# The five engine queues of an attention loop in another order

### What does this kernel compute?

```python
h = _layernorm(x, axis=-1) * (1 + ca) + sa
x = x + ga * _L0_attn_ref(h, ...)
h = _layernorm(x, axis=-1) * (1 + cb) + sb
x = x + gb * _L0_ffn_ref(h, ...)

# attention: n = 16 heads of h = 64 channels, s = 512 tokens
q, k, v = jnp.einsum('bsx,xAnh->Abnsh', input, w)
q = q + q_bias[:, None, :]
a = jnp.einsum('bnqh,bnkh->bnqk', q, k) * h ** (-0.5)
emb = jnp.einsum('sf,fnh->nsh', sins, positional * FREQS ** (-0.5))
pos_scores = jnp.einsum('bnqh,nvh->bnqv', q, emb) * h ** (-0.5)
a = a + relative_causal(pos_scores)
a = jax.nn.softmax(jnp.where(mask, a, NEG_INF), axis=-1)
o = jnp.einsum('bnqk,bnkh->bqnh', a, v).reshape(b, s, n * h)
out = o @ (out_kernel * (fan_in * fan_out) ** (-0.25)) + out_bias
```

### Which lines change?

All five queues of the step get another order. On TensorE the step becomes a straight list: the queries of head 1 are projected behind the pair's own first score tile, the queries of head 0 and the keys of the next pair in the first half of the step. The TensorE transposes of head 0 move to the end of the step and those of head 1 to the next step; `weighted` of pair `j - 2` moves to the end of step `j`, `project_out` now treats pair `j - 3`. VectorE's and ScalarE's evacuations follow that order, with waits that keep operands from being overwritten while they are read. GpSimd divides head 1 of a pair one step later, in two halves of two tiles each. The two halves of the DMA round trip are issued apart: the write of pair `j - 1` and the read of pair `j - 2` in step `j`. Batch work moves one or two steps later. The last pair's transposed tiles go to other buffers. Cut to its core:

```diff
 # DMA issues
-            def move_quads(j, par, h):
+            def put_quads(j, h):
                 sp.wait_ge(s["tq"], 2 * j + h + 1)
                 wait(sp, f"got{h}", 64 * j)
                 sp.dma_start(moved[h], quads[:, :]).then_inc(s["put"], 16)
+            def get_quads(j, par, h):
                 sp.wait_ge(s["put"], 16 * (2 * j + h + 1))
...
+            def step(j, par, b, a):
+                if j > 1:
+                    get_quads(j - 2, par, 0)
+                    get_quads(j - 2, par, 1)
+                between(b, a)
+                if j > 0:
+                    put_quads(j - 1, 0)
+                    put_quads(j - 1, 1)
 # GpSimd
+                if j > 0:
+                    low_q(j, 1)
...
+                if j > 0:
+                    divide_high(j - 1, 1 - par, 1)
...
+                    divide_low(j - 1, 1 - par, 1)
...
+                    low_q(j + 1, 0)
...
+                divide_high(j, par, 0)
...
+                divide_low(j, par, 0)
 # ScalarE
             def evac_k(j, h, source=prb[0]):
                 act.wait_ge(s["kp"], j + 1)
+                if h:
+                    wait(act, "sc", 8 * j)
...
+                    evac_v(j + 3, prb[1], *V_OF[a - 1][1:])
...
+                    evac_pt(j - 2, 0)
...
+                    evac_o(j - 3)
                 high_q(j, 1)
...
                 for k in range(8):
                     exps(j, par, k)
...
+                    if j > 1 and k == 1:
+                        evac_pt(j - 2, 1)
+                    if after and k == (1 if before else 5):
+                        high_q(j + 1, 0)
+                    if after and k == (2 if before else 5):
+                        evac_k(j + 1, 0)
+                    if after and before and k == 5:
+                        evac_k(j + 1, 1)
 # TensorE
             def step(j, par, b, a, first, last):
...
+                scores(j, 0)
+                project_q(j, None if first and a < 5 else b, a, 1)
+                scores(j, 1)
...
+                    project_q(j + 1, n, m, 0)
+                scores(j, 2)
...
+                scores(j, 3)
...
+                    transposes(j - 2, par, 1)
...
+                    project_v(prb[1], *V_OF[a][1:])
+                if after:
+                    project_k(j + 1, n, m)
+                scores(j, 4)
+                scores(j, 5)
...
+                    project_out(j - 3, (a - 3) % PAIRS)
+                scores(j, 6)
+                scores(j, 7)
...
+                transposes(j - 1, 1 - par, 0)
+                if a == 3 and not last:
+                    turn_x(b + 1)
+                if j > 1:
+                    weighted(j - 2, par, 8 * ((j - 2) // 8) + 4 * ((j - 2) % 8 // 4) + 4)
 # VectorE
             def evac_q(j, a, h):
                 dve.wait_ge(s["qp"], 2 * j + h + 1)
+                if h == 0:
+                    wait(dve, "sc", 8 * j - 4)
...
                 for k in range(8):
-                    if k == 4 and before and after:
-                        evac_q(j + 1, (a + 1) % PAIRS, 0)
                     scores(j, par, k)
-                    if before and k == 1:
+                    if k == 0 and before:
+                        evac_q(j, a, 1)
+                    if k == 1 and j > 2:
+                        low_o(j - 3)
+                    if k == 1 and before and after:
+                        evac_q(j + 1, nxt, 0)
+                    if k == 3 and before:
+                        transpose_top(j - 1, 1 - par, 0)
+                    if k == 7 and before:
                         transpose_top(j - 1, 1 - par, 1)
...
+                    if k == 5 and before:
+                        if after:
+                            low_k(j + 1, 0)
+                        recip(j, par, 0)
...
                 recip(j, par, 1)
                 if after:
-                    evac_q(j + 1, (a + 1) % PAIRS, 1)
+                    low_k(j + 1, 1)
```

More of the change, by code:

```diff
@@ L392, in between @@
                     open_rows(12 + 4 * a, 16 + 4 * a)
-                if b > 0 and a == 1:
+                if b > 0 and a == 4:
                     store(b)
-                if b > 0 and a == 3:
+                if b > 0 and a == 5:
                     sp.wait_ge(s["lt"], b)
@@ L409, in turn @@
                 for a in range(PAIRS):
[L410 to L413, removed]
+                    step(8 * b + a, a % 2, b, a)
+            def step(j, par, b, a):
[6 more added lines that the diff above has]
+                    put_quads(j - 1, 1)
             batches(turn)
+            get_quads(NJ - 2, 0, 0)
+            get_quads(NJ - 2, 0, 1)
             sp.wait_ge(s["scat"], 64 * (B - 1))
@@ L531, in copy @@
                 half = n & 1
-                waits(gp, ("pch", 1), ("vhi", n + 1), ("vlo", n + 1))
+                waits(gp, ("pch", 1), ("vlo" if i else "vhi", n + 1))
                 there, here = ((hhi, vhi), (hlo, vlo))[i]
@@ L549, in modulate @@
                 p = b - 1
-                waits(gp, ("modb", 16 * B), ("xh", b))
+                waits(gp, ("modb", 16 * B), ("xh", b), ("scat", 64 * (b - 1)))
                 gp.tensor_tensor(row[:, :, 0:D], xh[:, :, :], one(modb, p, 1).to_broadcast([P, QT, D]), ALU.mult)\
@@ L587, in low_q, with divide @@
                 gp.tensor_tensor(qlo[:, h, :], qx[:, h, P:S], qhi[:, h, :], ALU.subtract).then_inc(s["ql"], 1)
-            def divide(j, par, h, *others):
-                waits(gp, ("pch", 1), ("rc", 2 * j + h + 1), *others)
-                for q in ORDER:
+            def divide(j, par, h, tiles, name):
+                waits(gp, ("pch", 1), ("rc", 2 * j + h + 1))
+                for q in tiles:
                     part = prob[:, par, h, QOFF[q]:QOFF[q] + P * (q + 1)]
@@ L595, in divide, with divide_high, divide_low @@
                                            ALU.mult, ALU.mult)
-                    if q == LOW:
-                        end.then_inc(s["nt"], 1)
-                end.then_inc(s["nm"], 1)
+                end.then_inc(s[name], 1)
+            def divide_high(j, par, h):
+                divide(j, par, h, (3, 2), "nt")
+            def divide_low(j, par, h):
+                divide(j, par, h, (1, 0), "nm")
             def turn(b, first, last):
                 for a in range(PAIRS):
[L602 to L649, removed]
@@ new lines, in turn, with step @@
+                    step(8 * b + a, a % 2, b, a, first, last)
+            def step(j, par, b, a, first, last):
+                end = last and a == PAIRS - 1
+                if j > 0:
+                    low_q(j, 1)
+                if first and a < 2:
+                    (split_wv, split_wo)[a]()
+                if first and a in (1, 2):
+                    copy(0, a - 1)
+                if first and a == 2:
+                    high_wq(4, PAIRS)
+                    high_wk(4, PAIRS)
+                    low_wk(4, PAIRS, "whp", 4)
+                if not first and not last and a == 2:
+                    normed1(b + 1)
+                if not first and a == 1:
+                    biased(b)
+                if j > 0:
+                    divide_high(j - 1, 1 - par, 1)
+                if not last and a == 4:
+                    copy(b + 1, 0)
+                if j > 0:
+                    divide_low(j - 1, 1 - par, 1)
+                if not first and a == 5:
+                    normed2(b)
+                if not end:
+                    low_q(j + 1, 0)
+                if last and a == PAIRS - 2:
+                    biased(B)
+                divide_high(j, par, 0)
+                if not last and a == 4:
+                    low(b + 1)
+                if not first and a == 5:
+                    modulate(b)
+                divide_low(j, par, 0)
+                if first and a == 2:
+                    low_wq(4, PAIRS, 0, "whp", 2)
+                    low_wq(4, PAIRS, 1, "whp", 3)
+                if not last and a == 1:
+                    root(0, b + 2)
+                if not first and a == 3:
+                    root(1, b)
+                if not last and a == 4:
+                    copy(b + 1, 1)
+                if not first and a == 6:
+                    gated(b)
+                if not first and a == 7:
+                    scatter(b, range(QT))
+                if end:
+                    gp.wait_ge(s["scat"], 64 * b)
@@ L795, in evac_pt @@
                 act.wait_ge(s["tr"], 2 * j + i + 1)
+                wait(act, "pv", j)
                 act.activation(pt[:, i, :], trb[0][:, 0:3 * P], ACT.Copy).then_inc(s["evB"], 1)
@@ L801, in evac_last @@
                 h, g = divmod(i, 3)
+                if h:
+                    act.wait_ge(s["put"], 16 * 2 * (NJ - 1))
                 act.activation(group_last(h, g), source[:, 0:GW[g]], ACT.Copy)\
@@ L856, in step @@
                 before, after = not (first and a == 0), not (last and a == PAIRS - 1)
+                if j > 1 and not (last and V_OF[a - 1][0] and a > 0):
+                    wait(act, "pv", j - 2)
```

(196 more changed lines are left out.)

30 lines of the change are left out of this document (6 added, 24 removed).

### What does the profiler show before the change?

One profiled execution on the slowest core, in us unless ns is written; L12 is line 12 of the kernel. 1 busy time (PEld: TensorE's weight loads), 2 busy tenths in 40 slices (PEclk: granted clock), 3 DMA queues, 4 the chain that ended last, 5 costly groups with the idle time before them and its releaser, 6 DMA issues. The chain is left out here.

```text
span 929.7 us, 17619 instructions
## 1 busy us (share of the span) xinstructions
PE 795.4 (86%) x5153; PEld 622.6 (67%) x5153; DVE 698.5 (75%) x2051; ACT 649.5 (70%) x1822; POOL 585.7 (63%) x863
## 2 busy tenths in 40 slices
PE   8888888978888888888887898888897888889986
PEld 5566666666666666666665676666675666667986
DVE  6777877777877787777877787787777787777554
ACT  6676777767776777767776777777776777664653
POOL 5745466756766677756685676666675656573455
PEclk9899999999999999999999999999999999999999
DMA  7445567565455555445444545445554544446761
GB/s 274 142 153 176 171 190 228 183 217 179 157 182 173 188 179 162 145 151 174 155 156 131 175 148 171 151 133 164 162 159 143 165 138 162 151 159 200 271 200 42
DMA packets 117793, 157.07 MB, mean 169 GB/s; under 512 B 13975, under 2 KB 93704, under 8 KB 117441
## 3 DMA queue, kind: packets, MB, share of 16 engines
q1 hardware_dynamic: 114336, 149.74, 50.5%
q0 software_dynamic: 3072, 5.94, 1.8%
q10 hardware_dynamic: 288, 0.26, 0.1%
HBM read 83.73 MB, written 74.63 MB: 170 GB/s over the span
## 5 line engine op out<-in xcount | busy, mean ns | idle before, releaser
L594 POOL TENSOR_SCALAR prob<-prob,rsum 128x512 f32<-128x512 f32 x508 | 261.5, 533 | 209.0 <-DVE rsum L1555 203.3
L789 ACT ACTIVATE prob<-srow,nmax 128x512 f32<-128x512 f32 (+3 forms) x512 | 285.3, 558 | 153.0 <-DVE nmax L1535 149.9
L1535 DVE CUSTOM_DVE_ANT_0 srow<-bank,consts 128x512 f32<-128x512 f32 (+3 forms) x512 | 244.3, 485 | 162.6 <-issue 159.7
L1086 PE MATMUL bank<-khi,qhi 128*128 128x512 f32 (+2 forms) x384 | 140.3, 365 | 115.2 <-DVE klo L1567 80.9
L1086 PEld LDWEIGHTS bank<-khi,qhi 128*128 128x128 f32 x384 | 73.7, 192 | 156.1 <-POOL qlo L587 89.2
L1543 DVE STREAM_TRANSPOSE quads<-prob 128x896 f32<-128x896 f32 x126 | 139.5, 1107 | 11.4 <-DMA moved<-quads 9.2
L587 POOL TENSOR_TENSOR qlo<-qx,qhi 128x384 fp32r<-128x384 f32 x127 | 127.4, 1003 | 16.7 <-ACT qhi L756 15.8
L1086 PE MATMUL bank<-khi,qlo 128*128 128x512 f32 (+2 forms) x384 | 134.7, 351 | 0.0
L1086 PE MATMUL bank<-klo,qhi 128*128 128x512 f32 (+2 forms) x384 | 134.0, 349 | 0.0
L789 ACT ACTIVATION_READ_ACCUMULATOR prob<-srow,nmax 128x1 f32 x512 | 96.7, 189 | 0.0
L1126 PE MATMUL bank<-top,v 128*64 128x256 f32 x756 | 95.0, 387 | 0.4 <-DMA top<-moved 0.4
(11 more groups left out here) (276 smaller groups left out, 1590.9 us busy)
## 6 DMA issues: line engine op xcount, KB each, us to landing
moved<-quads SPq DMA_DIRECT2D x126, 448.0 KB
top<-moved SPq DMA_DIRECT2D x504, 112.0 KB, 2.4
xbuf<-fill SPq DMA_DIRECT2D x32, 192.5 KB, 3.1
x<-xbuf SPq DMA_DIRECT2D x13, 385.0 KB
raw<-in_w SPq DMA_DIRECT2D x16, 256.0 KB
prob<-in_w SPq DMA_DIRECT2D x16, 256.0 KB
h2T<-in_xt SPq DMA_DIRECT2D x8, 256.0 KB, 3.0
out<-row SPq DMA_DIRECT2D x8, 256.0 KB, 2.7
```

Source lines behind the costliest of these rows:

```text
L594: end = gp.tensor_scalar(part, part, rsum[:, par, 4 * h + q:4 * h + q + 1], 1.0, ALU.mult, ALU.mult)
L789: act.activation(prob[:, par, h, QOFF[q]:QOFF[q] + P * (q + 1)], srow[:, k % 4, 0:P * (q + 1)], ACT.Exp, bias=nmax[:, par, k:k + 1], scale ...
L1086: last = pe.matmul(out, a[:, h, (q - 1) * P:q * P], b[:, h, 0:P * (q + 1)], start=(i == 0), stop=(i == 2))
L1535: dve.tensor_tensor_reduce(out=srow[:, k % 4, 0:w], in0=scb[k % 2][:, 0:w], in1=mask[:, S - w:S], scale=-1.0, scalar=BIG, op0=ALU.add, op1 ...
```

### How fast was the old version?

| | |
|---|---|
| time, median of 3 runs (lowest to highest) | 938.62 us (929.13 to 944.52) |
| the profiled execution's own time | 931.47 us |
| its span | 929.7 us |
| mean granted TensorE clock | 0.972 of full |
| TensorE busy | 795.4 us (86%) |
| VectorE busy | 698.5 us (75%) |
| ScalarE busy | 649.5 us (70%) |
| GpSimd busy | 585.7 us (63%) |

### What was predicted before the run?

The prediction took the hand-over between head pairs, not one engine, as the bound; about 1.0 us a step over 62 steps, 62 us off 938.6 us, gave 876 us, range 846 to 920 us.

### Did it help?

Run time went down by 8.2%.

The changed kernel takes 856.78 us (median of 4 runs, 854.86 to 859.83) against 935.87 us for the kernel before on the same chip: a ratio of 0.918, 95% interval 0.9112 to 0.9247. The profiled execution took 859.83 us with a span of 858.0 us. The kernel before also has longer executions at a lower granted clock (929 to 951 us over all its executions here); the ratios leave the longest of them out, and the profiled one is among the shorter, so neither a ratio nor a difference of spans follows from the medians alone.

What follows compares the result with a forecast made beforehand.

Steps and rivals of the forecast that it cites:

- the chain behind the hole: At each pair's first score product: head 1's queries and keys, projected last in the step before, keep TensorE waiting 1.55 us.
- The early projection of the keys: In the first half of the step before: keys projected there, so operands are made while TensorE has other work; no separate size.
- the cover: Ahead of each pair's first score product: weighted sums and transposes occupy TensorE while operands are made; no separate size.
- The step lengths: In the loop over head pairs: 12.05 us a step, TensorE busy 10.50 us, 1.55 us to win; 96 us over 62 steps.
- The term that was mis-sized: In the loop: about 1.0 us a step won, 62 us, as VectorE's 9.20 to 10.19 us nearly fill a 10.5 us step.
- The tail: After the last pair: transposes, weighted sums and output projection come up to a step later, lengthening it by perhaps 5 us.
- The other side: Inside the step: queues blocking each other cost 2 us where 1.55 us is freed, about 967 us; chance of slower 0.08.

### Why was the prediction right?

The predicted 876 us, range 846 to 920, stood against 856.78 us measured.

**The main cause.** In the kernel before, TensorE stood still at the first score tile of each pair, 1.55 us in steps without batch work, waiting for operands that were projected too late (80.9 us for low keys and 33.2 us for low queries over the run). The change puts the weighted sums of an older pair, some 2.4 us of TensorE work that depends on nothing recent, right ahead of that tile. Moving only this one call in the kernel before took it from 1 to 0.9588 of its time (interval 0.9504 to 0.9673), half of the 0.082 that the whole change gains, and left 3.9 us of those 114.1 us of waits, beside 3.8 us at score products for which the profile names no releaser.

**One reading was off.** The prediction gave as the chain behind the hole that queries and keys of head 1 are projected last in the step before. Only the queries of head 1 are; the keys of both heads are projected after the sixth score tile, and the low keys that ended the wait at 431.75 us were those of head 0, made from 430.97 us on. Those keys were projected from 428.06 us, ScalarE took them out of PSUM only from 429.98 us, and VectorE split them behind its eighth score tile (at 430.78 us):

```profile
428.06 0.40 PE L1044 MATMUL bank<-hhi,whi 128*128 128x512 f32 x1
...
429.98 0.57 ACT L750 ACTIVATE khi<-bank 64x512 fp32r<-64x512 f32 x1
```

That the operands came too late for the first score product stands.

**The other half is what keeps the next waits from opening.** Filling the first hole alone opened a wait of 61.4 us for a PSUM bank; making the low keys of the second head at the end of the step removed that wait, but the time only went to 0.9505 of the kernel before, since 30.3 us of waiting for the bank of the TensorE transposes and 26.5 us for the DMA round trip appeared. In the changed kernel those two are 0.7 and 1.9 us. The same low keys moved by themselves, with the hole still open, were worth nothing (0.9993). The early projection of the keys, which the prediction named beside the cover, is worth 20 us: with the keys late again the changed kernel took 876.32 us, and the first score tile waited for low keys again, 42.7 us in 31 steps, in which VectorE's batch work or a transpose that waited for its buffer came ahead of them. The other steps the weighted sums cover. With the first score tile put back ahead of the weighted sums, and the keys early, it took 932.36 us: no score product waited for low keys, but for low queries 36.7 us, and the query projection 31.6 us, a wait that this move makes itself. What the later transposes are worth, no run moved by itself.

**The step lengths.** The prediction took 10.50 us as TensorE's floor for a step and 1.55 us as what could be won. In the batch of pairs 32 to 39 half of the steps kept TensorE busy throughout, at 10.48 to 10.96 us; at 10.54 us nearly the whole 1.55 us is won. (The second stretch that the prediction took for a step of 12.05 us ends 0.22 us before the next first score product; that step lasted 12.27 us.)

**The term that was mis-sized.** The prediction expected 1.0 us a step over 62 steps, 62 us, because VectorE's 9.20 to 10.19 us nearly fill a step. The loop gave 1.33 us a step over 63 steps, 83.8 us. First, there was more to win: 1.55 us is the hole of a step without batch work, while over the run the waits for low keys and low queries came to 114.1 us in 62 cases, 1.84 us each. In the batches 3 to 6 the gain was 12.7 us in eight steps, a little over 8 x 1.55 us. Second, in the 10.54 us step VectorE, busy for 9.93 us, did not hold TensorE up: the low keys that it makes last are needed only at the fifth score tile. Where its batch work is longer it did, as the prediction said: in the seventh step of the batch it was busy for 12.40 of 12.76 us, and TensorE waited 1.02 us for low keys. Batch 1 gave only 3.5 us: there VectorE's transpose waited 16.7 us for its buffer to be written out. In five of its steps the same DMA queue also writes the rows that initialize the expert buffer; the kernel before writes them in the same batch with 9.2 us of such waits, and no run took them out, so this cause is not shown. VectorE's low keys stand behind that transpose, and the next projection waited for them, as the timeline of the changed kernel shows:

```profile
113.70 1.11 DVE L1598 STREAM_TRANSPOSE quads<-prob 128x896 f32<-128x896 f32 x1 [3.91 <-DMA moved<-quads]
...
115.65 0.50 PE L1077 MATMUL bank<-hhi,whi 128*128 128x512 f32 x1 [1.70 <-DVE klo L1628]
```

**The tail.** The prediction gave "perhaps 5 us" for the longer tail and left it out of the sum. From the last pair's first score tile to the end the kernel needs 12.2 us more, with TensorE 6.1 us longer idle (17.7 for 11.6) and 6.2 us longer busy (95.4 for 89.2). Work that used to run ahead of the last pair's first score tile or in other steps now follows it (a query projection, an output projection, transposes), with nothing to cover its waits, and part of it runs at a lower granted clock. In the changed kernel, after the loop:

```profile
763.50 2.56 PE L1158 MATMUL bank<-top,v 128*64 128x256 f32 x12 [1.86 <-DMA top<-moved]
```

Too little taken for the loop (62 for 83.8 us) and nothing taken for the tail partly cancel, which is why the forecast of 62 us lies as near to the 79 us measured as it does.

**The other side.** The prediction's way to a slower kernel was that the new waits between queues would cost more than the hole. In the changed kernel ScalarE does wait 104.8 us for queries and GpSimd 149.0 us for ScalarE's part of them, but score products wait only 5.5 us for GpSimd's low queries. That another order can cost more than it frees shows the run in which the keys were late again and the first score tile stood ahead of the weighted sums: 1089.4 us, with all other parts of the change in place, 156.7 us of it in TensorE's wait for low keys.

The Trainium skill, "Perfetto Trace Analysis", section "Optimization Strategies", says to optimize the engines on which a waiting matmul engine depends. The trace agrees that TensorE's waits were the thing to remove (its idle time in one batch went from 14.58 to 2.53 us), but no engine that it waits for became faster here: VectorE's busy time rose from 698.5 to 705.6 us.

### What carries over to other kernels?

When one engine stands still at the same instruction in every step of a loop, look for work in its own queue whose inputs are long ready and put it ahead of that instruction; here one moved call was worth 4% of the time. Then read the waits again, since filling a hole brings the next consumer forward, and a bank or a transfer that was in time before becomes the new limit: only the chain of moves gave the 8%. Price the drain of a deeper pipeline too, since its waits after the last step have nothing to cover them.

### What was not expected of the hardware?

Two holes of nearly the same length can be followed by different clocks. In the kernel before, a hole of TensorE ahead of the sixth step of a batch and the 30 products behind it, then the hole ahead of the seventh step and the 30 products behind that one, up to the value projection in both steps (start:end, length, busy us of TensorE, granted clock as a share of full, DMA share, GB/s):

```profile
389.95:392.54 2.59, 0.00 (x0) 1.00 0.49 186
392.54:397.80 5.26, 5.26 (x30) 0.68 0.48 151
404.91:407.65 2.74, 0.00 (x0) 1.00 0.14 55
407.65:411.35 3.70, 3.70 (x30) 1.00 0.39 127
```

After 2.59 us of idle TensorE the granted clock averaged 0.68, which is a mix of the upper level (2.4 GHz) and the lower (1.2 GHz); after 2.74 us it stayed at 1.00. So the length of a hole alone does not tell whether the clock falls behind it, and what else decides it no run here shows. The fall cost 1.56 us (5.26 for 3.70 us of the same work). It stands in the same step of each of the last seven batches of the kernel before, whose granted clock is 0.88 to 0.89, so it cost some 11 us over that run (an estimate, 7 x 1.56 us). In the changed kernel's batch above the granted clock is 1.00 throughout. It falls elsewhere in that kernel: in its tail, behind the 1.86 us wait shown in the part on the tail, twelve products took 2.56 us where the same twelve took 1.47 us in the loop. TensorE's busy time over the run is no shorter (800.1 for 795.4 us), so the gain of the change is idle time that went, and not a higher clock.
